# Layer one of a graph network with 82 edge groups, its last body of seven slots with two dense tiles over three slots each

### Which function is being tuned?

```python
norm = dinv[row] * ew * dinv[col]

def gcn_layer(h, W, b):
    h = h @ W.T + b
    msg = norm * h[row]
    out = segment_sum(msg, col, num_segments=n)
    return relu(out)

h = gcn_layer(layernorm(x), W1, b1)
x = x + gcn_layer(h, W2, b2)
x = x + moe(layernorm(x))      # 8 experts, top 2
```

### What does the change do?

Layer one gets 82 groups. Its last body has seven slots, with two dense tiles over three slots each, and one slot without a dense part. The last dense tile's row is done in that last slot, and the last gathered tile's row behind it, with no dense work left beside it.

```diff
@@ -51,7 +51,7 @@
 GATHERED_2 = 33
 DENSE_1 = TILES - GATHERED_1
 DENSE_2 = TILES - GATHERED_2
-GROUPS_1 = 83
+GROUPS_1 = 82
 GROUPS_2 = 100
 SLOTS = 15
 BODIES = 5
@@ -59,6 +59,8 @@
 DENSE_STARTS = (0, 4, 8, 12)
 DENSE_SLOTS = (4, 4, 4, 3)
 DENSE_PER_BODY = len(DENSE_STARTS)
+LAST_DENSE_STARTS = (0, 3)
+LAST_DENSE_SLOTS = (3, 3)
 KEPT_PER_BODY = DENSE_PER_BODY - 1
 ROW_SLOTS = (0, 2, 4, 5, 8, 9, 11, 12, 14)
 DENSE_ROW_SLOTS = (4, 9, 12, 0)
@@ -85,7 +87,7 @@
 PIECE = 9
 MIDDLE = 4
 PIECES = 6
-assert LAST_SLOTS == 8 and 3 * GATHERED_1 < GROUPS_1 and DENSE_1 == DENSE_PER_BODY * BODIES + 2
+assert LAST_SLOTS == 7 and 3 * GATHERED_1 < GROUPS_1 and DENSE_1 == DENSE_PER_BODY * BODIES + 2
 assert GATHERED_1 + BODIES + 1 == GATHERED_2 and DENSE_2 == KEPT_PER_BODY * BODIES + 1
 assert GROUPS_2 == 2 * 50 and DENSE_2 == 16 and GATHERED_2 == 33 and GATHERED_2 <= SUMMED
 
@@ -1756,13 +1758,18 @@
             def exists(i, j):
                 return not isinstance(i, int) or dense_number(i, j) < DENSE_1
 
-            def phase_of(slot):
-                j = max(k for k in range(DENSE_PER_BODY) if DENSE_STARTS[k] <= slot)
-                phase = slot - DENSE_STARTS[j]
-                return j, phase, phase == DENSE_SLOTS[j] - 1
+            def phase_of(i, slot):
+
+                in_last = isinstance(i, int) and i == BODIES
+                starts, sizes = (LAST_DENSE_STARTS, LAST_DENSE_SLOTS) if in_last else (DENSE_STARTS, DENSE_SLOTS)
+                j = max(k for k in range(len(starts)) if starts[k] <= slot)
+                phase = slot - starts[j]
+                return (j, phase, phase == sizes[j] - 1) if phase < sizes[j] else (None, None, False)
 
             def row_of(i, slot):
 
+                if isinstance(i, int) and i == BODIES and slot == LAST_SLOTS - 1:
+                    return final_dense
                 if slot not in ROW_SLOTS or (isinstance(i, int) and i == 0 and slot < 4):
                     return None
                 q = i * ROWS_PER_BODY + (ROW_SLOTS.index(slot) - 2)
@@ -1968,14 +1975,17 @@
 
 
 
-            BUILT = ((0, 1, 2), (3, 4, 5), (6, 7), ())
+            BUILT = {0: (0, 1, 2), 1: (3, 4, 5), 2: (6, 7), 3: (), None: ()}
+            HOT = {0: (2, 3, 4), 1: (5, 6, 7), 2: (), 3: (), None: ()}
 
             def sp_body(sp, i, slots=SLOTS):
                 for s in range(slots):
-                    j, phase, last = phase_of(s)
+                    j, phase, last = phase_of(i, s)
                     g = group_of(i, SLOTS, s + AHEAD)
                     if not isinstance(i, int) or g.n < GROUPS_1:
                         e.sp_indices(sp, g)
+                    if isinstance(i, int) and i == BODIES and s == LAST_SLOTS - 1:
+                        sp_own(sp, gathered.own, gathered.m)
                     if s in OWN_LOADED:
                         used, dense = OWN_ORDER[OWN_LOADED.index(s)]
                         if dense is not None:
@@ -1987,17 +1997,17 @@
 
             def pool_body(pool, i, slots=SLOTS):
                 for s in range(slots):
-                    j, phase, last = phase_of(s)
+                    j, phase, last = phase_of(i, s)
                     if last and exists(*dense_after(i, j, 1)):
                         pool_records(pool, *dense_after(i, j, 1))
                     e.pool_gather(pool, group_of(i, SLOTS, s))
 
             def dve_body(dve, i, slots=SLOTS):
                 for s in range(slots):
-                    j, phase, last = phase_of(s)
+                    j, phase, last = phase_of(i, s)
                     r, before, g = row_of(i, s), row_before(i, s), group_of(i, SLOTS, s)
-                    hot = [(i, j, b) for b in ((2, 3, 4), (5, 6, 7), (), ())[phase]]
-                    following = dense_after(i, j, 1)
+                    hot = [(i, j, b) for b in HOT[phase]]
+                    following = dense_after(i, j, 1) if last else None
                     if not isinstance(i, int) or g.n + 1 < GROUPS_1:
                         e.dve_place(dve, group_of(i, SLOTS, s + 1))
                     if before:
@@ -2069,9 +2079,11 @@
                 with eng.Fori(1, BODIES) as i:
                     body(eng, i)
 
-            gathered, dense = row_of(BODIES, LAST_SLOTS), row_of(BODIES, LAST_SLOTS + 1)
             final = group_of(BODIES, SLOTS, LAST_SLOTS - 1)
-            assert gathered.m == GATHERED_1 - 1 and dense.m == TILES - 1 and dense.q == TILES - 1
+            own_loops = row_of(BODIES, LAST_SLOTS + 1).loop
+            final_dense = Row(TILES - 2, TILES - 1, DENSE_1 - 1, None, None, own_loops)
+            gathered = Row(TILES - 1, GATHERED_1 - 1, None, TILES - 1, own_loops, own_loops)
+            assert dense_tile(BODIES, 1) == TILES - 1 and dense_number(BODIES, 1) == DENSE_1 - 1
 
             with nc.Block() as block:
                 @block.sync
@@ -2109,7 +2121,6 @@
                     dve_own(dve, gathered, final.n)
                     dve_bias(dve, gathered)
                     dve_self_loops(dve, gathered)
-                    dve_bias(dve, dense)
 
                 @block.scalar
                 def _(act):
@@ -2117,24 +2128,16 @@
                     act_body(act, BODIES, LAST_SLOTS)
                     act_relu(act, gathered)
                     act_row(act, gathered)
-                    act_relu(act, dense)
-                    act_row(act, dense)
                     act.wait_ge(s_store, 16 * TILES)
 
                 @block.tensor
                 def _(pe):
                     pe_fields(pe, 0, 0)
                     bodies(pe, pe_body)
-                    pe_body(pe, BODIES, LAST_SLOTS - 1)
-                    e.pe_sum(pe, final)
-                    e.pe_turn(pe, final)
-                    pe_apply(pe, range(BLOCKS_AHEAD, 2 * BLOCKS_AHEAD - 8))
+                    pe_body(pe, BODIES, LAST_SLOTS)
                     pe_own(pe, gathered)
-                    pe_apply(pe, range(2 * BLOCKS_AHEAD - 8, 2 * BLOCKS_AHEAD))
                     pe_product(pe, gathered)
-                    pe_apply(pe, range(2 * BLOCKS_AHEAD, TILES))
                     pe_row(pe, gathered)
-                    pe_product(pe, dense)
 
 
         def second_layer(within, s_again, e):
```

### Where does the old version spend its time?

How to read it: one execution, slowest core, us unless ns; L and a number is a source line. 1 busy time by engine, 2 the same in 40 slices (tenths; PEclk the granted TensorE clock), 3 DMA queues, 4 the chain that set the end, 5 groups by cost and what they waited for, 6 DMA issues and landing times.

```text
span 2806.3 us, 60368 instructions
## 1 busy us (share of the span) xinstructions
PE 2573.4 (92%) x21600; PEld 2259.7 (81%) x21600; DVE 1282.7 (46%) x3190; ACT 971.6 (35%) x2010; POOL 1977.8 (70%) x2065
## 2 busy tenths in 40 slices
PE   4858899899999899999589999999999999999987
PEld 3647798788888788888478888888888888888866
DVE  8344355446446445546014444444444444444443
ACT  2432233223324223324014343334434343434343
POOL 3157777777777777777377777777777777777773
PEclk8779999999999999999789999999999999999999
DMA  5134554554654654554675554545455555555442
GB/s 167 53 110 149 173 161 136 192 162 117 197 174 120 206 163 115 186 187 119 224 222 156 155 160 146 164 144 162 146 162 152 155 154 153 153 152 154 142 116 60
DMA packets 196875, 429.41 MB, mean 153 GB/s; under 512 B 65168, under 2 KB 115992, under 8 KB 194666
## 3 DMA queue, kind: packets, MB, share of 16 engines
q0 software_dynamic: 97680, 266.86, 32.5%
q1 hardware_dynamic: 79498, 142.46, 15.6%
q10 hardware_dynamic: 19536, 17.86, 2.0%
HBM read 354.82 MB, written 72.19 MB: 152 GB/s over the span
## 4 chain that ended last, share of the span: by engine, by line
POOL 35%; issue 12%; PE 3%; DMA 0%; POOLq 0%; ACT 0%; DVE 0%; DVEq 0%; ACTq 0%
POOL ring L1625 35%; PE bank L2186 1%; PE bank L1384 1%; PE bank L1365 1%; PE bank L1668 0%; DMA ring<-table,idx 0%; PE bank L1678 0%; POOLq L104 0%; POOLq L1623 0%; PE bank L2174 0%; POOLq L2295 0%; PE bank L1353 0%; POOLq L2255 0%; ACT sum_rows L1655 0%; ACT L1322 0%
## 5 line engine op out<-in xcount | busy, mean ns | idle before, releaser
L1625 POOL DMA_INDIRECT ring<-table,idx x2013 | 1925.6, 957 | 652.5 <-issue 609.6
L1889 PE MATMUL bank<-adjacency_tile,rows 128*128 128x128 f32 x4312 | 499.8, 278 | 0.0
L1889 PEld LDWEIGHTS bank<-adjacency_tile,rows 128*128 128x128 f32 x4312 | 494.7, 195 | 1.6
L1384 PE MATMUL bank<-moe_w_sb,hidden 128*128 128x256 f32 x1568 | 414.2, 389 | 3.7 <-ACT hidden L1375 3.7
L1365 PE MATMUL bank<-buf_a,moe_w_sb 128*128 128x128 f32 x3136 | 414.8, 278 | 0.0
L1365 PEld LDWEIGHTS bank<-buf_a,moe_w_sb 128*128 128x128 f32 x3136 | 395.3, 193 | 10.1
L1375 ACT ACTIVATE hidden<-bank,moe_b_sb 128x128 f32<-128x128 f32 x784 | 240.1, 365 | 407.7 <-PE bank L1365 407.2
L1668 PE MATMUL bank<-ring,place 128*32 128x256 f32 x4026 | 288.2, 393 | 96.0 <-DMA ring<-table,idx 87.7
L2186 PE MATMUL bank<-adjacency_piece,rows 128*128 128x128 f32 x3136 | 375.5, 276 | 0.0
L1655 ACT ACTIVATE sum_rows<-bank 128x256 f32<-128x256 f32 x183 | 70.3, 384 | 871.9 <-PE bank L1668 861.7
L1848 PE MATMUL bank<-weights_by_block,source_low_hot 128*128 128x98 f32 x2816 | 359.3, 282 | 11.8 <-DVE weights_by_block L1837 11.8
(11 more groups left out here) (210 smaller groups left out, 1827.8 us busy)
## 6 DMA issues: line engine op xcount, KB each, us to landing
adjacency<-adjacency_tile SPq DMA_DIRECT2D x16, 3136.0 KB, 11.9
adjacency_piece<-adjacency SPq DMA_DIRECT2D x80, 512.0 KB
ring<-table,idx POOLq DMA_INDIRECT x2013
adjacency_piece<-adjacency SPq DMA_DIRECT2D x16, 576.0 KB
rows<-in_x SPq DMA_DIRECT2D x7, 896.0 KB, 12.3
table<-rows SPq DMA_DIRECT2D x7, 896.0 KB, 4.1
buf_a<-table SPq DMA_DIRECT2D x49, 128.0 KB
table<-buf_a ACTq DMA_DIRECT2D x49, 128.0 KB
```

The costliest lines, as they stand in the source:

```text
L1384: last = nc.tensor.matmul(expert_p[e % 2], hidden[e % 2][:, f * P:(f + 1) * P], store.moe_w2_sb[:, e, f, :], start=(f == 0), stop=(f == 1))
L1625: nc.gpsimd.indirect_dma_start(ring[:, g.slot * GROUP + c, :], None, table, bass.IndirectOffsetOnAxis(ap=idx[:, layer, g.lane, c:c + 1], a ...
L1889: last = nc.tensor.matmul(apply_p[:, k * P:(k + 1) * P], rows[:, h, k * P:(k + 1) * P], adjacency[:, h, :], start=False, stop=(h == TILES ...
```

### How long did it take before?

| what | value |
|---|---|
| time, median of 3 runs | 2801.9 us (2799.92 to 2804.07) |
| profiled execution, its own time | 2808.6 us |
| its span in the profile | 2806.3 us |
| PE busy | 2573.4 us (92%) |
| POOL busy | 1977.8 us (70%) |
| DVE busy / ACT busy | 1282.7 us (46%) / 971.6 us (35%) |
| granted TensorE clock, mean | 0.96 |

### Did it help?

Run time stayed within half a per cent, down by 0.2%.

The changed kernel takes 2801.32 us (median of 20 runs, 2795.21 to 2807.4), the kernel before 2806.76 us (20 runs beside them, 2797.67 to 2815.09). The ratio is 0.998, with a 95% interval of 0.9971 to 0.9989: 5.4 us less, between 3.1 and 8.1 us. The three runs shown ahead of the prediction, around 2801.9 us, are the first of the twenty and lay at the low side.

A forecast was written before the change was run, and what follows sets the result against it. POOL was taken to bound layer two, so only an earlier first gather could gain: PE's multiplication ends 15.3 us earlier, about half given back, gather 7.7 us earlier, 2801.9 - 7.7 = 2794.2. Predicted 2794.0 us, range 2790.8 to 2797.4.

The forecast's parts named there:

- POOL sets layer two from its first gather on: Layer two: POOL issues gathers one after another, waiting 0.3 us for PE in all, so kernel time moves with the first gather.
- a first gather 7.7 us earlier: Layer boundary: layer two's first gather starts at 1371.7 us instead of 1379.44, 7.7 us earlier.
- the anchor: Whole kernel: the starting time of 2801.9 us, from which 7.7 us were subtracted to give 2794.2 us.
- The second step that failed: End of layer one: from 1259.4 us on, the last multiplication ends near 1353.8 instead of 1369.1, 15.3 us earlier.
- Two dense tiles over three slots each: Last body of layer one: two such tiles from 1259.4 us, each sized by an earlier tile's 47.2 us of PE.
- The dense tile's store, for which the bulk loads wait: End of layer one: this store lands near 1361.3 us, and SyncE's five bulk loads wait for it.
- From the last multiplication's end to the last store's issue: End of layer one: final group's sum and turn, then dense and gathered tiles' chains in sequence, 8.5 us, to near 1362.3.
- From that end to the first gather: Layer boundary: from the last multiplication's end near 1353.8 us to layer two's first gather at 1371.7, put at 17.9 us.
- the one added behind the issue of SyncE's five bulk loads of the features: Layer boundary: the first gather comes 2.9 us after the loads' issue, which itself takes 7.45 us, has ended.
- the loads' issue end last: Layer boundary: the loads' way gives a first gather at 1371.7 us, later than the last store's way at 1369.5.
- The strongest way to slower: Layer boundary: last small store lands 14 us after issue behind bulk loads, builds starve; 2804.5 us; slower by over 0.2%: 0.03.

### Why was the prediction right or wrong?

The prediction said that POOL sets layer two from its first gather on, so that the change acts only by moving that gather. That holds: in the changed kernel no gap between two of POOL's gathers in layer two is longer than 0.3 us. From the first gather to the end of the span the profiles of all kernels have 1426 to 1435 us, in an order that doesn't follow the changes; the two of the kernel before alone have 1426.9 and 1434.8.

It forecast a first gather 7.7 us earlier and 2794.0 us (its sum gives 2794.2), with a range of 2790.8 to 2797.4. Measured were 2801.3 us against 2806.8, 5.4 us less, with an interval of 3.1 to 8.1. The direction and the gain's order of size were right, the level was not. The first step that failed is the anchor: the sum started from 2801.9 us, the median of three runs that lay within 4.2 us, and the range was drawn around it. Twenty runs of the same kernel spread over 17.4 us with their median at 2806.8; in two later sets its median was 2805.5 and 2810.8. The profile whose moments the sum used was itself of a run of 2808.6 us. Of the 7.3 us between forecast and time, that accounts for 4.9 us, and the gain, 5.4 instead of 7.7 us, for the rest.

The second step that failed is that the sum took one state of the kernel before as fixed. It counted as gain the 3.8 us wait at the last group's sum and the slow matmuls behind it, as one profile shows them, and put PE's arrival at its last seven or eight groups at 1259.4 us, as in that profile. Whether that wait is there depends on when PE comes to the last body. In the first profile of the kernel before PE came at 1259.4 (the first sum of the last body of groups), waited for the last rows and needed 120.1 us from there to layer two's first gather. In a second profile of the same kernel PE came at 1265.3, the rows were there, and it needed 113.2 us. The changed kernel, at 1264.7, needed 110.9. So the change is worth 9.2 us against the early case and 2.3 us against the late one, and the time's 5.4 us lie between. In the eight profiles taken, all of the same work up to there, PE came at 1259 in two, at 1261 in two and near 1265 in four; that is too few for a share. The late case had paid already: PE waited 4.6 us for gathered rows at 1195.8. What the wait at the last sum is, one profile shows: with the last 3136 KB adjacency store moved behind the last sum, 83 groups and the old order kept, the last sum ran through at 1345.4 where the rows had come at 1348.7. The time of that kernel, 0.9993 of before (0.9978 to 1.0008), doesn't show what the wait is worth over many runs.

The main cause of the gain is thus the 83rd group. Without it PE has 2.7 us less work at the end of layer one: 113.65 us with 83 groups in the new order, 110.91 with 82; 113.2 with 83 in the old order where nothing waits, 110.4 with 82. The times bear it out for the new order: the kernel with 83 groups in it took 1.0005 of before, the changed one 0.998, which I estimate as 0.25% between them, give or take 0.18%. To this comes, in those runs where PE is early, the wait for the group's rows with the low clock behind it, up to 6.9 us (120.1 - 113.2). That the wait makes up the rest of the 5.4 us is argued from profiles and not shown by times. Nothing shows that the new order of the dense tiles pays. With 82 groups and the old order the stretch took 110.4 us, 0.5 less than with the new one, and the kernel 0.9987 of before (0.9972 to 1.0002); with the new order alone, 83 groups, the kernel took 1.0005 of before (0.9989 to 1.0021), although in its profile that order too takes the wait away where PE is early. By their times alone the changed kernel and the one with 82 groups and the old order can't be told apart.

The terms one by one. Two dense tiles over three slots each were put at 94.4 us of PE; they took 95.3, so the shortened tile didn't starve. The dense tile's store, for which the bulk loads wait, was put to land 7.5 us after the last multiplication's end; it landed after 6.8. From the last multiplication's end to the last store's issue the prediction had 8.5 us; it took 8.1. From that end to the first gather it had 17.9 us; it took 15.6. The term that was mis-sized there is the one added behind the issue of SyncE's five bulk loads of the features, 2.9 us, taken for a fixed cost of the boundary: it took 1.3. Its reason was wrong too, for the prediction had the loads' issue end last. In the changed kernel it ended at 1374.30, 0.5 us before layer two began; with the loads started one store earlier it ended 9.5 us before, and the first gather came not earlier but 1.9 us later, counted from the same first sum. What ends last is the store of the last tile, 128 KB, beside the loads: its last packet moved 0.8 us before layer two began, in the kernel before and in the changed one. With the loads behind the boundary, layer two began 2.15 us after that store's issue instead of 6.8, the first gather came 4.6 us earlier, and the kernel took 0.9969 of before (0.9955 to 0.9983); that kernel's loads then cost one stop of POOL of 5.92 us in layer two. The strongest way to slower that was named, a small store landing only behind bulk loads, is this mechanism; it had been there in the kernel before already, with 6.4 us from the store's issue to layer two against 6.8 in the changed kernel, so the change hardly added to it, and the 14 us that were feared did not come.

### What carries over to other kernels?

Where two engines run at nearly the same pace, a wait that one profile shows in the last slot can be absent in the next run; price a change against both cases, and take the level from many runs, not from three that agree. Look at a block's boundary for the small transfer that ends it. Bulk loads beside it can cost more than their issue: without them layer two began 4.6 us earlier. But moved loads land later, so look for what waits for them: here POOL then stood still once for 5.9 us, and the time was 0.11% below that of the changed kernel, within the noise.

### What did the runs show of the hardware that was not expected?

A store of 128 KB took 2.1 us from issue to landing by itself and over 6 us beside bulk loads, and sharing is not all of it: for several us it didn't move at all. The parts of the queues in two stretches of the kernel before, from 1372.2, where its last store is issued, to 1375.8, and from there to 1378.5 (queue, packets, MB, share of the 16 DMA engines; q1 carries the bulk loads, q10 ScalarE's store):

```profile
q1 hardware_dynamic: 1216, 1.23, 101.3%
```

```profile
q1 hardware_dynamic: 902, 0.91, 94.9%
q10 hardware_dynamic: 144, 0.13, 14.0%
```

In the first 3.6 us not one packet of the store moved; then all 144 did within 2.7 us. In the changed kernel it was the same: issued at 1368.05, the last store moved its first packet at 1372.0 and its last by 1374.05. The Trainium skill, on the page "DMA: Bandwidth & Descriptors", section "Issuing engines are not separate DMA queues", says that transfers run on the same 16 DMA engines and interleave, whichever engine issued them. The second stretch agrees, 902 and 144 packets side by side. The same page's section "Queues, rings and completion order" has each DMA engine go round between its queues packet by packet. By that, store packets that stood in their queue would have moved from the first stretch on, and here none did; what held them, no run shows.

PE's clock fell behind a short wait. The granted clock of the kernel before in four stretches around its last sum (the columns are stretch, us, busy us of PE, PEld, DVE, ACT and POOL, granted clock, DMA share, GB/s):

```profile
1336.50:1343.50 7.00, 7.00 (x65) 7.00 (x65) 0.00 (x0) 0.00 (x0) 2.77 (x3) 1.00 1.04 422
1343.50:1349.50 6.00, 2.17 (x26) 0.77 (x24) 0.00 (x0) 0.00 (x0) 0.00 (x0) 0.90 0.48 156
1349.50:1357.00 7.50, 7.00 (x42) 6.75 (x40) 0.29 (x1) 0.38 (x1) 0.00 (x0) 0.62 0.01 2
1357.00:1369.00 12.00, 12.00 (x106) 11.90 (x105) 0.91 (x2) 0.93 (x2) 0.00 (x0) 1.00 0.03 12
```

PE was busy for 2.2 of 6.0 us, and in the 7.5 us behind that the mean granted clock was 0.62, so most of them at 1.2 instead of 2.4 GHz. So the wait cost more than its 3.8 us: 32 matmul instructions took 5.70 us there, and 3.79 us for the same 32 in the second profile of the kernel before, where PE didn't wait. From the start of the last sum to the end of the last multiplication it was 25.3 us in the first profile and 18.5 in the second, 6.8 us in all, of which some 3 are the slow matmuls and not the wait.
